# A selective scan in 1024-element instructions, semaphores cleared inside GpSimd's part of a stage, and token rows kept on chip past their stage

### Which function is being tuned?

```python
# u, delta: 256 channels; A: 256 x 16 states; B, C: 16 per token
deltaA  = exp(einsum('bld,dn->bldn', delta, A))
deltaBu = einsum('bld,bln,bld->bldn', delta, B, u)
def step(h, inp):
    dA_t, dBu_t, C_t = inp
    h = dA_t * h + dBu_t
    y = einsum('bdn,bn->bd', h, C_t)
    return (h, y)
```

```python
w, idx = top_k(scores, 2)
h   = silu(einsum('td,ehd->teh', xt, W1)) * einsum('td,ehd->teh', xt, W3)
out = einsum('teh,edh->ted', h, W2)
y   = einsum('te,ted->td', cw, out)
```

### What does the change do?

The two halves of a state are scanned by one instruction of 1024 elements. Its multiplier at the second half's first element is held at zero in PSUM (ScalarE's exponentials of that half leave the element out). From the second chunk on, the state carried into the second half is added to the input term's first element by a one-element ScalarE operation. VectorE's next input term is issued ahead of the scan, where it stood between the two halves. Semaphores are cleared in GpSimd's own part of a stage, and those of the first norm now too. The rows of the attention stage are held in a tensor that outlives the stage, and its wait for their stores is taken out; GpSimd's wait for them in the next stage stands as before.

```diff
 # moe
-                if used_up:
-                    clear(used_up)
...
                     if before:
                         before["pool"](pool)
+                    if used_up:
+                        clear(used_up)
                     pool.wait_ge(src_ready, 1)
                     for done in given.rows_stored:
                         pool.wait_ge(done, 16)
...
 # scan_inputs, GpSimd
+                    clear(first_norm)
...
 # scan
                 def scanned(c, n):
-                    return (c * NS + n + 1) * HV
+                    return c * NS + n + 1
...
 # ScalarE
+                    def first_factors(c):
+                        act.activation(first[:, c % 2, :], a_neg[:, 1, :], ACT.Exp,
+                                       scale=delta[:, 1, c * CH:c * CH + 1]).then_inc(first_ready, 1)
+                    def carry(c, n):
+                        if n in DVE_N:
+                            act.wait_ge(db_dve, c * NDN + (DVE_N.index(n) + 2))
+                        else:
+                            act.wait_ge(db_pool, c * NPN + (POOL_N.index(n) + 1))
+                        act.wait_ge(first_ready, c)
+                        term = db[:, n % RB, 1, 0:1]
+                        act.activation(term, st[:, n, 1, CH - 1:CH], ACT.Identity, bias=term,
+                                       scale=first[:, c % 2, n:n + 1]).then_inc(carried, 1)
...
+                            if c > 0 or n >= RA:
+                                act.wait_ge(st_ready, scanned(c, n - RA))
                             for j in range(HV):
-                                if c > 0 or n >= RA:
-                                    act.wait_ge(st_ready, scanned(c, n - RA) - HV + (j + 1))
-                                act.activation(bank(DA_BANK + (n % RA) * HV + j),
-                                               delta[:, j, c * CH:(c + 1) * CH], ACT.Exp,
+                                act.activation(bank(DA_BANK + (n % RA) * HV + j)[:, j:],
+                                               delta[:, j, c * CH + j:(c + 1) * CH], ACT.Exp,
                                                scale=a_neg[:, j, n:n + 1]).then_inc(da_ready, 1)
+                            if c > 0:
+                                carry(c, n)
+                            if n == NS - 2 and c + 1 < NC:
+                                first_factors(c + 1)
...
 # VectorE
+                    dve.memset(PS[:, DA_BANK * CH:(DA_BANK + RA * HV) * CH]
+                               .rearrange("p (r j t) -> p r j t", j=HV, t=CH)[:, :, 1, 0:1], 0.0).then_inc(da_zero, 1)
...
-                            for j in range(HV):
-                                dve.wait_ge(da_ready, (c * NS + n) * HV + (j + 1))
-                                dve.tensor_tensor_scan(st[:, n, j, :], bank(DA_BANK + (n % RA) * HV + j),
-                                                       db[:, n % RB, j, :], initial=st[:, n, j, CH - 1:CH],
-                                                       op0=ALU.mult, op1=ALU.add).then_inc(st_ready, 1)
-                                if j == 0 and n + 1 in DVE_N:
-                                    input_term(c, n + 1)
-                                if j == 0 and n == NS - 1 and not last:
-                                    input_term(c + 1, 0)
+                            if n + 1 in DVE_N:
+                                input_term(c, n + 1)
+                            if n == NS - 1 and not last:
+                                input_term(c + 1, 0)
+                            dve.wait_ge(da_ready, (c * NS + n + 1) * HV)
+                            if c > 0:
+                                dve.wait_ge(carried, (c - 1) * NS + n + 1)
+                            dve.tensor_tensor_scan(st[:, n].rearrange("p j t -> p (j t)"),
+                                                   bank(DA_BANK + (n % RA) * HV, HV),
+                                                   db[:, n % RB].rearrange("p j t -> p (j t)"),
+                                                   initial=st[:, n, 0, CH - 1:CH],
+                                                   op0=ALU.mult, op1=ALU.add).then_inc(st_ready, 1)
...
 # attention
-                                   lambda c: ROWS_BANK if c < NC - 1 else Q_BANK)
-                clear(used_up)
+                                   lambda c: ROWS_BANK if c < NC - 1 else Q_BANK, rows=rows_sb[:])
...
                         out_rows.store(sp, c)
-                    for done in out_rows.rows_stored:
-                        sp.wait_ge(done, 16)
...
                     pool.memset(ctxt[:], 0.0).then_inc(ctxt_zero, 1)
+                    clear(used_up)
...
+        rows_sb = sb("rows_sb", [P, 2, TPC, P], on=ew, side="right")
```

More of the change, by code:

```diff
@@ L832, in scan_constants @@
             modulation_vectors(dve, 1, 0)
+        first_norm_at = len(live)
         layernorm("a0", 0, 0, 1, loads=small_loads[3:],
@@ L836, in build @@
                               dve_end=scan_constants))
+        first_norm = live[first_norm_at:]
         sc = ExitStack()
@@ L1046, in scan @@
                 yg = sb("yg", [P, HV, CH], on=ctx)
+                first = sb("first", [P, 2, NS], on=ctx)
                 st_zero = sem("st_zero")
+                da_zero = sem("da_zero")
+                first_ready = sem("first_factor")
+                carried = sem("carried")
                 b_spread = sem("b_spread")
@@ L1192, in _ @@
                     act.preload_act_table_set("natural_log_exp_and_others")
+                    def first_factors(c):
[10 more added lines that the diff above has]
+                                       scale=first[:, c % 2, n:n + 1]).then_inc(carried, 1)
+                    act.wait_ge(da_zero, 1)
                     def take_centre(c):
```

### What did one profiled run look like?

The page is one execution under the profiler, slowest core; times in us unless marked ns, Lnnn a source line. Parts: engine busy times, 40 slices in busy tenths (PEclk is TensorE's granted clock), DMA queues, the critical chain, the costliest instruction groups (busy, mean ns, idle before and its releaser), DMA issues. The chain is left out here.

```text
span 776.0 us, 8207 instructions
## 1 busy us (share of the span) xinstructions
PE 563.3 (73%) x2334; PEld 356.7 (46%) x2334; DVE 512.2 (66%) x802; ACT 350.2 (45%) x610; POOL 424.1 (55%) x341
## 2 busy tenths in 40 slices
PE   6681587776777785189899779999578815777774
PEld 4230132322222233166677657777247614656664
DVE  3575999999999993734434437889849555333331
ACT  4677644353453433134444226778533622343330
POOL 1062799898997991147777415567000003776670
PEclk9895689999999997589999989999699965999998
DMA  4000756334445313911111220000500000111115
GB/s 125 3 8 4 136 113 117 100 90 112 105 103 112 98 54 101 341 39 45 49 49 56 72 68 1 1 0 1 163 0 1 28 27 21 47 54 44 46 50 171
DMA packets 43978, 53.44 MB, mean 69 GB/s; under 512 B 6304, under 2 KB 28896, under 8 KB 43552
## 3 DMA queue, kind: packets, MB, share of 16 engines
q1 hardware_dynamic: 38944, 42.70, 21.3%
q0 software_dynamic: 4992, 10.23, 4.6%
HBM read 44.39 MB, written 8.52 MB: 68 GB/s over the span
## 5 line engine op out<-in xcount | busy, mean ns | idle before, releaser
L1127 PE MATMUL PS<-prod,ident 128*128 128x512 f32 x256 | 136.1, 662 | 34.2 <-POOL prod L1268 29.7
L1268 POOL TENSOR_TENSOR prod<-st,cs 128x1024 f32<-128x1024 f32 x64 | 149.2, 2360 | 17.5 <-DVE st L1307 17.5
L1307 DVE TENSOR_TENSOR_SCAN st<-PS,st,db 128x512 f32<-128x512 f32 x128 | 156.0, 1275 | 0.0
L1220 ACT ACTIVATE PS<-delta,a_neg 128x512 f32<-128x512 f32 x128 | 88.0, 690 | 108.6 <-DVE st L1307 108.6
L558 POOL DMA_INDIRECT xb_f<-h_rows_f,src_f x78 | 75.7, 971 | 56.9 <-DVE src_f L658 33.8
L462 PE MATMUL PS<-expert_w,xt_f 128*128 x312 | 104.5, 460 | 0.1
L566 POOL DMA_INDIRECT y_rows_f<-ob_f,dest_f x78 | 77.5, 994 | 49.3 <-DVE ob_f L686 31.6
L1127 PEld LDWEIGHTS PS<-prod,ident 128*128 128x128 f32 x256 | 50.1, 206 | 97.9 <-POOL prod L1268 49.4
L681 DVE TENSOR_TENSOR hid_f<-sg_f,PS 128x352 f32<-128x352 f32 (+1 forms) x78 | 36.8, 471 | 71.2 <-PE PS L462 50.9
L521 ACT ACTIVATE sg_f<-PS 128x352 f32<-128x352 f32 (+1 forms) x78 | 33.0, 424 | 102.0 <-PE PS L462 102.0
L1595 POOL TENSOR_TENSOR half<-sq 128x512 f32<-128x512 f32 x32 | 41.3, 1295 | 52.7 <-ACT sq L1546 51.6
(11 more groups left out here) (283 smaller groups left out, 1025.8 us busy)
## 6 DMA issues: line engine op xcount, KB each, us to landing
cs<-bc_rows SPq DMA_DIRECT2D x64, 256.0 KB, 3.7
bb<-bc_rows SPq DMA_DIRECT2D x20, 256.0 KB, 4.5
expert_w<-in_w SPq DMA_DIRECT2D x2, 1408.0 KB, 7.7
expert_w<-in_w SPq DMA_DIRECT2D x4, 512.0 KB, 8.9
yb<-y_rows_f SPq DMA_DIRECT2D x8, 256.0 KB, 3.2
expert_w<-in_w SPq DMA_DIRECT2D x2, 1024.0 KB, 6.5
yb_f<-y_rows_f SPq DMA_DIRECT2D x8, 256.0 KB, 4.6
xb_f<-h_rows_f,src_f POOLq DMA_INDIRECT x78, 2.5
```

The costliest lines, as they stand in the source:

```text
L1127: mm = pe.matmul(bank(Y_BANK + j), ident[:], prod[:, n % RP, j, :], start=(n == 0), stop=(n == NS - 1))
L1220: act.activation(bank(DA_BANK + (n % RA) * HV + j), delta[:, j, c * CH:(c + 1) * CH], ACT.Exp, scale=a_neg[:, j, n:n + 1]).then_inc(da_rea ...
L1268: pool.tensor_tensor(prod[:, n % RP], st[:, n], cs[:, n % RC, :].unsqueeze(1).broadcast_to([P, HV, CH]), ALU.mult).then_inc(prod_ready, 1)
L1307: dve.tensor_tensor_scan(st[:, n, j, :], bank(DA_BANK + (n % RA) * HV + j), db[:, n % RB, j, :], initial=st[:, n, j, CH - 1:CH], op0=ALU.m ...
```

### What were the times without the change?

| what | value |
| --- | --- |
| median of three runs | 777.52 us (776.18 to 780.73) |
| profiled execution, its own time | 777.78 us |
| span of the profiled execution | 776.0 us |
| TensorE matmul busy | 563.3 us, 73% |
| VectorE busy | 512.2 us, 66% |
| GpSimd busy | 424.1 us, 55% |
| ScalarE busy | 350.2 us, 45% |

### Faster or slower?

The kernel now needs 0.76% less time.

The kernel after took 772.74 us (median of 20 runs, 768.89 to 777.96), the kernel before 778.67 us (median of 20 runs, 773.23 to 783.37). The ratio is 0.9924, with a 95% interval of 0.9903 to 0.9946: faster by 5.9 us. The forecast was 769.5 us, against 777.5 before, so 8 us less.

What follows compares the result with a forecast made beforehand. VectorE was taken to bound the scan stage, with GpSimd close behind. From 777.5 us, 6 for the scan stage and 2.2 for the attention stage's end came off, giving 769.3; 769.5 us was predicted, range 764.5 to 774.5.

Steps and rivals of the forecast that it cites:

- What a scan costs: Scan stage, VectorE: one scan of 1024 every 2.25 us where two took 2.36, freeing about 7 us.
- a start that doesn't grow with the length: Scan stage, VectorE: estimated at about 0.11 us per scan, with 64 such starts spared.
- What of it reaches the end of the stage: Scan stage: of about 7 us freed on VectorE, 6 us were to be gained.
- GpSimd's lag: Scan stage: GpSimd's untouched 196.5 us, near VectorE's new total of about 202, should eat a little of the gain.
- VectorE without an idle gap: Scan stage: scans and input terms, 156.0 + 53.0 = 209.0 us, were taken to fill VectorE entirely.
- the path through TensorE's order: Scan stage: GpSimd's lag reaches VectorE through the order of TensorE's work; only 'a little' of the gain lost.
- The carry on ScalarE: Scan stage: an estimated 0.3 us beside about 1.3 us of exponentials, less than the 2.25 us scan running meanwhile.
- The strongest way to a slower kernel: Scan stage: the carry makes VectorE wait 0.25 us for each of 64 states, 16 us, giving 785 us; slower: chance 0.05.
- The rows past the attention stage: End of the attention stage: without the store's wait about 2.2 of 2.7 us go.
- The meeting of the engines: End of the attention stage: stays when about 2.2 of the 2.7 us after the last rows copied go.
- The clearing: Semaphore clearing elsewhere: moves GpSimd work that nobody waits for, so nothing gained.

Runs made afterwards that it cites:

- A head start for GpSimd alone: The changed kernel with the very first scan issued ahead of the second input term; 773.3 us against 780.0 for the kernel before, ratio 0.992.
- the scan's part alone: The kernel before plus the scan of 1024, the carry and the early input term, clearing and attention rows as before; 777.9 us against 779.25, ratio 0.9987.

### Why was the prediction right, and which of its terms were off?

The direction and the size class were right: 772.7 us measured, 769.5 forecast, in a range of 764.5 to 774.5. The gain was 5.9 us (ratio 0.9924, 0.9903 to 0.9946) and not 8.2. It was partly luck that the total came so close: in the scan stage the forecast missed a gain of 3.0 us and took the losses some 5 us too small.

**What a scan costs.** The forecast had four scans of 512 in a row (one every 1.18 us), assumed that 512 elements take 1.07 us of it, which no row of the kernel before shows, and so put a start that doesn't grow with the length at 0.11 us and a scan of 1024 at 2.25 us. It was 2.25 us, and 64 times 0.11 us are the 7 us that were forecast. The busy time of the scans fell by 8.1 us. The Trainium skill, "DVE: opcode table, instruction layouts, handler registers and perf-mode slots", section 6, says that the scan's feedback makes it run at half throughput. The trace agrees: the scan's length doubled, the 512 elements more cost 1.07 us, 2.1 ns each, while an input term of 1024 elements takes 1.20 us, at most 1.2 ns each.

**What of it reaches the end of the stage.** This is the step that was mis-sized, on both sides. The forecast freed 7 us of VectorE, let GpSimd's lag eat 1 us and kept 6. The stage, from VectorE's first input term to the first experts, got 3.2 us shorter in the profile (228.4 to 225.2 us), and 2.4 to 5.4 us in four profiles of kernels with the new scan.

The gain was larger than forecast. With GpSimd's products cut to half their length, and nothing else, VectorE finished its scans 9.4 us sooner than the old program with the same cut (199.7 against 209.1 us). The forecast had added up the busy times of scans and input terms to 209.0 us and read this as VectorE without an idle gap. But that sum counts overlapping instructions twice and leaves out VectorE's other work, and it is chance that it equals the 209.1 us of the stretch. All of VectorE's work together filled 206.0 us of them. For 3.0 us VectorE stood idle, as its gate of a finished chunk waited three times for TensorE's last sum. With the next input term issued ahead of a whole scan these waits are gone, as the traces show it; no run took this step apart from the longer scan. So 7 us of work and 3.0 us of waits went, and 0.8 us of a new wait at the very start came.

The loss was larger too, and it is the main cause of the missing time: the engines wait for each other. With whole products VectorE finished its scans only 4.5 us sooner (204.6 against 209.1 us). It needs a row of B from TensorE, and TensorE spreads it in its program's order, behind the sum of a product that GpSimd may not have finished. GpSimd has 196.5 us of work in the stage, and while it made an input term between two products, TensorE stood idle for 2.4 us. VectorE, which never waited for that row before, waited for it 5.2 us in four places: 0.8 us at the start and 4.4 us in three places, each behind such a standstill. With the halved products only the 0.8 us were left. At the end the last product started 1.6 us behind the end of the last scan, where it had been 0.2 us, which takes the 4.5 us down to 3.2.

TensorE's clock has a large part in these three waits. After the standstill its granted clock was 0.64 in the stretch of the longest one, most of it at 1.2 GHz, and the four matmuls of a sum took 2.91, 3.43 and 3.50 us in the three places, against 1.98 us at 2.4 GHz. That is 0.9 to 1.5 us longer, for waits of 1.28, 1.67 and 1.48 us. This split is worked out from the traces; no run changed the clock alone.

The forecast had named the path through TensorE's order, but sized it without a row. A head start for GpSimd alone brought no gain: with its first product 1.5 us earlier the stage took 226.1 us, in one trace. In four traces with whole products the waits of VectorE within the scans were 2.7, 5.2, 6.5 and 7.0 us, and it took 202.4, 204.6, 205.9 and 206.4 us from the first input term to the end of the last scan: what differs is the waiting, and its amount changes even between traces of one scan program.

**The carry on ScalarE.** The strongest way to a slower kernel was that the one-element operation would hold up every scan, at 0.25 us for each of 64 states. It stands in 48 of them, as the first chunk has none. It took 0.37 us (0.3 estimated), and the two exponentials took 1.30 us together (1.3 estimated). That fits inside the 2.25 us of the scan that runs meanwhile, and VectorE's waits in the kernel after name ScalarE nowhere in the scans.

**The rows past the attention stage.** 2.2 us were forecast for the wait that was taken out. From the start of the last row copy to the next stage 1.43 us pass instead of 3.29, and 1.42 or 1.43 us in four other kernels with the kept rows: 1.9 us gained. The meeting of the engines, which stays, takes 0.83 us from the end of the copy, and not the 0.5 that the forecast left for it. With this part alone the kernel took 774.7 us against 779.25 (ratio 0.9954, 0.9917 to 0.9991). The stores still have to land before the gathers, but the routing ahead of these takes 19.3 us.

**The clearing.** Nothing was forecast, and no gain shows: with the clearing of semaphores put back the ratio to the kernel before was 0.9893 (0.9857 to 0.993), by the medians of all runs 0.991, against 0.9924 for the whole change.

**The sum.** 3.2 + 1.9 = 5.1 us of the measured 5.9. The profiles differ by 6.0 us, and the rest comes from stretches in which the change at most moves the clearing and the place of the rows: the scans began 0.5 us later, the stretch from the first experts to the attention stage was 1.5 us longer, the attention stage 0.2 us longer, and the last stage 3.1 us shorter. Such differences are of the size that executions of one kernel show among each other (768.9 to 778.0 us in 20 runs of the kernel after), and these go with TensorE's granted clock: the four shortest runs had 0.895 to 0.900, the four longest 0.883 to 0.887. What stays open is why the scan's part alone, whose stage was 5.4 us shorter, measured 777.9 us against 779.25 (ratio 0.9987, 0.995 to 1.0024, so at most 3.9 us less). Its profile lost 4.8 us in the first experts and the norm and features behind them, with a fall of the clock among the experts that the kernels before and after don't have; whether an earlier start makes such falls likelier wasn't tried.

### What carries over to other kernels?

When the bounding engine of a stage gets faster, look at the engine that comes next before counting the gain: here a second engine at 94% of the first one's work let through only 3.2 us of 9.4. Look for the idle time of the bounding engine in its list of waits, and not in a sum of busy times, which counts overlaps twice: 3.0 us of waiting stood there unseen, and they went when the input term was issued ahead of a long scan. Ask not only how much work the next engine has but in which order a third engine serves both, since a third engine that works in order makes the first wait for the second. Here TensorE, the third engine, also came back from its own wait at the lower clock. A wait for a store that only protects a buffer at a stage's end lay on the path, and keeping the buffer alive past the stage gave 1.9 us.

### What did the runs show of the hardware?

VectorE and GpSimd held each other up at the end of the scan stage, where VectorE reads both operands from SBUF. In the kernel after the norm's multiply of 512 elements (L1359), which takes 0.69 us, took up to 4.51 us while GpSimd's products ran, from the instructions that write h:

```profile
L1359 DVE TENSOR_TENSOR h<-h,delta x4: 678/686/4508, 282.6 to 297.6; 128x512 f32<-128x512 f32 x4
```

In both kernels with halved products it went the other way: the last product, beside three such multiplies, took 2.83 us where the others took about 1.3. The Trainium skill, "GPSIMD Engine Reference", section 1, says that the interfaces to SBUF are shared with VectorE and are contended for when VectorE has two SBUF inputs. The trace agrees, also in that the scans and input terms, which read one operand from PSUM, kept their 2.34 and 1.20 us beside GpSimd's products. The slow multiply did not lie on the path, as VectorE had to wait for TensorE behind it. The slow product did: its sums and the end of the stage stand behind it. With it, and with sums of 2.68 us instead of 1.98, the old kernel's stage came out 1.3 us longer with halved products than with whole ones.

A ScalarE operation on one element per partition took 0.37 us, and the engines' meeting behind the attention stage 0.83 us from the end of the last copy, alike within 0.01 us in the five kernels with the kept rows.
